# Gathers in the graph rounds: a wait for the second gather ahead in place of a memset between gathers

**Profiler page.** The page is one execution under the profiler, slowest core; times in us unless marked ns, Lnnn a source line. Parts: engine busy times, 40 slices in busy tenths (PEclk is TensorE's granted clock), DMA queues, the critical chain, the costliest instruction groups (busy, mean ns, idle before and its releaser), DMA issues. The chain is left out here.

```text
span 3546.5 us, 67171 instructions
## 1 busy us (share of the span) xinstructions
PE 3111.0 (88%) x24721; PEld 2700.6 (76%) x24721; DVE 1748.1 (49%) x5367; ACT 1285.3 (36%) x2184; POOL 2390.5 (67%) x3034
## 2 busy tenths in 40 slices
PE   1699998799699969986999988876999989999996
PEld 0477777687478847876787777765999989999996
DVE  6999993243423323345667566455433333333334
ACT  4555552000200000003666565543433333333334
POOL 3485654777677577755777777705777777777770
PEclk9699999999799979996999999976867677676765
DMA  4355555678567766761221221122222222222221
GB/s 153 139 190 182 188 189 200 220 274 278 182 220 273 267 200 215 276 229 36 48 48 46 44 47 44 37 88 76 46 45 45 46 46 45 45 46 46 45 45 31
DMA packets 163590, 436.03 MB, mean 123 GB/s; under 512 B 63497, under 2 KB 105650, under 8 KB 142918
## 3 DMA queue, kind: packets, MB, share of 16 engines
q1 hardware_dynamic: 91528, 303.37, 23.8%
q0 software_dynamic: 71744, 128.42, 15.4%
HBM read 338.11 MB, written 93.49 MB: 122 GB/s over the span
## 5 line engine op out<-in xcount | busy, mean ns | idle before, releaser
L1310 PE MATMUL ps<-arena 128*128 128x288 bf16 x7644 | 1103.6, 291 | 25.7 <-POOL arena L800 25.7
L1971 POOL DMA_INDIRECT arena<-table,idx_all x832 | 791.7, 952 | 357.5 <-issue 252.0
L822 POOL DMA_INDIRECT work_all<-parts_dram,idx_all x768 | 804.1, 1047 | 232.5 <-POOL pause L820 205.8
L1310 PEld LDWEIGHTS ps<-arena 128*128 128x128 bf16 x7644 | 766.2, 100 | 224.9 <-POOL arena L800 26.4
L1437 POOL DMA_INDIRECT arena<-table,idx_all x512 | 529.9, 1035 | 168.3 <-issue 154.8
L2144 PE MATMUL ps<-M,arena 96*128 96x96 f32 x1664 | 444.4, 367 | 31.3 <-DVE arena L2081 28.2
L2144 PEld LDWEIGHTS ps<-M,arena 96*128 96x128 f32 x1664 | 335.4, 250 | 33.0 <-issue 31.5
L1188 PE MATMUL ps<-arena,spare 128*128 128x245 bf16 x975 | 293.2, 308 | 28.3 <-ACT arena L878 18.2
L2075 DVE COPY arena<-ps 80x1024 bf16<-80x1024 bf16 x104 | 71.4, 687 | 494.3 <-PE ps L2130 494.3
L2146 PE MATMUL ps<-arena 80*128 80x96 bf16 x2496 | 304.2, 242 | 0.0
L878 ACT ACTIVATE arena<-ps 128x980 bf16<-128x980 f32 x234 | 231.4, 991 | 169.7 <-PE ps L1188 169.7
(11 more groups left out here) (382 smaller groups left out, 5261.3 us busy)
## 6 DMA issues: line engine op xcount, KB each, us to landing
arena<-blocks_dram SPq DMA_DIRECT2D x117, 1568.0 KB
blocks_dram<-arena SPq DMA_DIRECT2D x39, 1568.0 KB, 5.8
arena<-table,idx_all POOLq DMA_INDIRECT x1344
parts_dram<-arena SPq DMA_DIRECT2D x28, 504.0 KB, 3.1
work_all<-parts_dram,idx_all POOLq DMA_INDIRECT x768
ea_dram<-arena SPq DMA_DIRECT2D x1, 4992.0 KB, 13.3
TAB<-ea_dram SPq DMA_DIRECT2D x13, 384.0 KB, 3.8
arena<-ea_dram SPq DMA_DIRECT2D x1, 4992.0 KB, 15.5
```

Source lines behind the costliest of these rows:

```text
L822: eng.indirect_dma_start(out=gat_rows[kk % 3][:, u, :], out_offset=None, in_=parts_dram[:, :], in_offset=bass.IndirectOffsetOnAxis(ap=idx_ ...
L1310: last = nc.tensor.matmul(apply_ps[n % 2], blk[m % 3][:, b, :], Hs[:, b, :], start=b == 0, stop=b == NB - 1)
L1971: eng.indirect_dma_start(out=rows[g % NROW][:, u, :], out_offset=None, in_=table[:, :], in_offset=bass.IndirectOffsetOnAxis(ap=idx_all[:, ...
```

**Timings so far.**

| what | value |
|---|---|
| median of 3 runs | 3542.61 us (3535.13 to 3543.74) |
| the profiled execution: own time, span | 3548.32 us, 3546.5 us |
| busy over the span: PE, DVE, ACT, POOL | 88%, 49%, 36%, 67% |
| granted TensorE clock, mean | 0.853 |
| L822, the gathers of the rounds | 768, 804.1 us busy, first start at 148.0, last at 1556.3 |
| L820, the memsets between them | 764 |
| first block loads of round 3 | 926.68 us |
| stretch from 148 to 640 us, which holds round 1 | 492 us |
| DMA queues: hardware, software | 303.37 MB, 128.42 MB |

**Computes.**

```python
def _gcn_conv(x, src, dst, norm, W, b, n_nodes):          # layer 0, twice
    xw = x @ W
    msg = xw[src] * norm[:, None]
    agg = jax.ops.segment_sum(msg, dst, num_segments=n_nodes)
    return agg + b
def _mean_aggr(h, src, dst, num_nodes):                   # layer 1, twice
    msgs = h[src]
    summed = jax.ops.segment_sum(msgs, dst, num_segments=num_nodes)
    ...
...
x = _layernorm(x + _L0_gnn_ref(...), axis=-1)
x = _layernorm(x + _L1_gnn_ref(...), axis=-1)
x = _layernorm(x + _L2_gnn_ref(...), axis=-1)             # sums weighted by edge
x = _layernorm(x + _L3_gnn_ref(...), axis=-1)             # edge MLP, batch norm, sums
```

**Modification.** Before, GpSimd cleared a small tile ahead of each gather and waited for that memset. Now it waits, ahead of a gather, until the second gather ahead of it has landed. The landings are counted on two semaphores, one for the even and one for the odd gathers of a group (a DMA adds 16 when it lands), in place of one semaphore for each of the three buffers; TensorE waits for both counts. The stray loop's gathers and the waits for a free buffer stay as they were.

```diff
-        pause = sb("pause", [P, U])
...
-        got, paused = [sem(f"got{i}") for i in range(3)], sem("paused")
+        got = [sem("got_even"), sem("got_odd")]
...
                     if kk >= 3:
                         eng.wait_ge(applied, gather_end(kk - 3))
                     for u in range(U):
-                        if k or u:
-                            nc.gpsimd.memset(pause[:, :], 0.0).then_inc(paused, 1)
-                            eng.wait_ge(paused, kk * U + u - (r - 1))
+                        if kk or u >= 2:
+                            eng.wait_ge(got[u % 2], 16 * ((kk * U + u) // 2))
                         eng.indirect_dma_start(
                             out=gat_rows[kk % 3][:, u, :], out_offset=None, in_=parts_dram[:, :],
-                            in_offset=bass.IndirectOffsetOnAxis(ap=idx_all[:, GFIRST + k, u:u + 1], axis=0)).then_inc(got[kk % 3], 16)
+                            in_offset=bass.IndirectOffsetOnAxis(ap=idx_all[:, GFIRST + k, u:u + 1], axis=0)).then_inc(got[u % 2], 16)
...
                 def gathered_group(r, k, n):
                     kk = (r - 1) * NGATH + k
                     eng.wait_ge(gathot_up, kk + 1)
-                    eng.wait_ge(got[kk % 3], 16 * U * (kk // 3 + 1))
+                    eng.wait_ge(got[0], 16 * (U // 2) * (kk + 1))
+                    eng.wait_ge(got[1], 16 * (U // 2) * (kk + 1))
```

**Estimate beforehand.** TensorE set the end before; the two-in-flight limit on GpSimd's gathers was to take over in rounds 2 to 4, 60 us each, 180 in all: 3542.6 + 180, about 3720 us, range 3560 to 3900.

**Effect.** New time over old: 1.135, so slower.

The changed kernel takes 4017.9 us (median; 4004.81 to 4028.08) against 3539.74 us for the kernel before on the same chips: the ratio is 1.135, 95% interval 1.133 to 1.137. The forecast was 3720 us, slower, with a range up to 3900: the side was right, the size was not.

What follows compares the result with a forecast made beforehand.

Steps and rivals of the forecast that it cites:

- the pitch: GpSimd's time per gather in rounds 1 to 4: about half the start-to-landing time with two in flight, estimated at 1.85 us.
- the sign: Whole program: slower, given a chance of 0.78, against 0.1 for faster and 0.12 for within 0.3%.
- The removed memset: GpSimd ahead of each gather: removing it saves 0.39 us per gather, but that is not on the path.
- The loaded part: GpSimd's gathers while block loads are under way: 2.1 to 2.3 us each, taken as about half of a stretched round.
- The quiet pitch: GpSimd's gathers with no loads moving: 1.3 us each, half of a stray gather's 2.6 us.
- The slack: Round 3's body of 314 us, less 13 us for stray gathers, leaves 1.56 us per gather before GpSimd becomes the limit.
- a window of 492 us: Round 1, to the next round's start: it absorbs the same slower gather pitch, adding nothing to the forecast.
- The way named to the other side: Gathers beside block loads: landings in 2.6 us with two in flight, pitch 1.3 us, program 3530 us; faster given 0.1.

**Why the direction was right and the size wrong.**

The main cause of the slowdown, 478 us or 13.5%: each gather waits for the landing of the second one ahead, and a gather that meets one of the 1568 KB count matrices on its way lands only about when the matrix does, some 7 us after that was issued. So GpSimd issues its two gathers and then stands idle for 3.8 us on average and 5.5 us at most, 37 to 39 times in each of the four rounds. With no matrix loaded in rounds 2 to 4 the changed kernel took 3642.0 us, with half of each 3809.15 us, with all of each 4017.9 us. With three gathers in flight in place of two it took 3746.76 us, with four 3608.28 us, without the wait and without the memset 3525.5 us.

Point by point:

- That two in flight make the pitch about half the time from a gather's start to its landing was right, and so was the sign. The removed memset, 0.12 us and 0.27 us of wait each time, was held to be off the critical path: nearly so, taking it out alone made the kernel 0.3% faster.
- The step that failed is the pitch. The prediction took 1.3 us quiet, 2.1 to 2.3 us while matrices load, 1.85 us on the whole. Measured, rounds 2 to 4 took 432 to 439 us for 192 gathers; less 13 us for the stray ones that is 2.2 us each. The loaded part was too low, as it rested on two samples from the kernel before. One was a gather that took 4.6 us, but it had been issued 3.6 us after the load that it met. The other was a mean of 2.1 us over a group of eight, which was no landing time: GpSimd had issued the eight 1.3 to 2.2 us apart, and the last of them, issued 0.1 us before a load, took the 6.8 us until its reader started. That was the landing time beside a load, and it was in the trace of the kernel before:

```profile
972.62 0.95 POOL L822 DMA_INDIRECT work_all<-parts_dram,idx_all  x1 [0.27 <-POOL pause L820]
972.72 0.32 SPq L750 DMA_DIRECT2D arena<-blocks_dram  x1
...
979.38 0.88 PE L1236 MATMUL ps<-work_all,gathot 128*128 128x288 bf16 x3 [6.59 <-DMA work_all<-parts_dram,idx_all]
```

In the changed kernel two gathers caught by a transfer take 0.94 + 0.30 + 0.94 us and the long wait, which was 3.8 us on average: 6.0 us together, 3.0 each, and 3.5 each where the wait was 4.8. The quiet pitch was too low as well: in rounds without loads it was (312 - 13) / 192 = 1.56 us in place of 1.3, as GpSimd issues on 0.26 us or more after a landing and not every gather lands in 2.6 us. At 2.2 us in place of 1.85 us the three rounds get 192 x 0.35 x 3 = 202 us more than forecast.
- The slack was overrated. The prediction gave GpSimd 1.56 us a gather before it would set the round's length, from a stretch of 314 us that ended 26 us behind the last gather. In round 3 of the kernel before GpSimd waited 1.8 us for a free buffer in all; its 192 gathers spread over 286 us, (286 - 13) / 192 = 1.42 us each. That is 192 x 0.14 x 3 = 81 us more over the three rounds. At 1.56 us a gather, without loads, the start of one round to that of the next took 365 and 356 us where it was 332 and 340. With four gathers in flight a round's gathers took 317 us, and the program 3608 us: a round that is 31 us longer than before was not absorbed either.
- Round 1 was forecast to absorb the slower pitch, by a window of 492 us. The window was wrong: round 2's first gather had started at 596, not 640. Round 1's gathers took 376 us of the 448 and now take 447, and round 2 starts 47 us later, at 642.7. Round 1 did have slack, as GpSimd had waited 65.9 us there for a free buffer, but not enough. Stores of matrices hold gathers up as loads do: 39 long waits there.
- What the prediction left out: TensorE's clock. Its mean in the rounds fell from 0.96 or 0.97 to 0.82 to 0.84, and its busy time over the program rose by 106 us. This isn't a price of its own to be added to the gathers'. In rounds 2 to 4 GpSimd waited for a free buffer for 4.8, 0.8 and 1.1 us in all, so a slower TensorE did not hold the gathers back; and from a round's last gather to the next round's first it took 47 to 49 us, where it had been 72, 48 and 54. No run held the clock fixed, so a small share of its own is not excluded.
- The sum, on the two profiled executions: from the first gather of one round to the first of the next, round 1 grew by 47 us, rounds 2 and 3 by 149 and 146, and round 4 by 146 to its last gather, where nothing for round 1 and 60 for each other had been forecast. Behind the last gather of round 4 the changed kernel was 24.5 us quicker (1990.2 to 1965.7 us to the end). That makes the 463 us by which the span grew.
- The way named to the other side, that landings come in 2.6 us with two in flight even beside the loads, because the rest was queue behind other gathers, fell: with only two in flight, a gather that meets a load still took 5.2 us from its start in the median, and up to 7.4.

That the gathers stand behind the load's data, and don't share the engines with it, shows in the trace of the changed kernel: with two gathers issued 1 and 2 us after a load, the engines moved 1.38 MB of the load from 1.3 to 5.3 us behind its issue and nothing of the gathers, whose 64 packets followed when most of the load was through. Why the engines serve them in this order was not tested by a run of its own. The Trainium skill ("DMA: Bandwidth & Descriptors", the section on queues, rings and completion order) says that each engine takes its queues in turn and drains a whole packet of one, many descriptors, before it switches. If a matrix's share on one engine is one such packet, the gather's few rows stand behind the whole share, and the wait should shrink with the matrix. The measured waits agree: those over 1.9 us last 3.8 us on average with whole matrices and 2.5 us with half, and with none a wait lasts 2.4 us at most. No run here shows how large a packet in that sense is.

**What to carry to other kernels.**

A wait on a landing turns the longest latency, not the median, into the issue rate: size the number in flight so that it spans the longest landing, here some 7 us at 1.25 us an issue, so by this estimate six; four still left 61 us of waits a round. Better bound it by the buffers alone, as the kernel before did. A stream of small gathers beside large loads has two latencies; read both from the timeline before multiplying a mean. The time from the first of eight issues to their reader, divided by eight, is no landing time. And slack is read from how long the issuing engine waits for a free buffer, not from the length of the stretch: an engine that waits 1.8 us in 286 has next to none.

**What was not expected of the hardware.**

A gather of 128 rows of 576 B landed in 2.6 us from its start (median) when no load moved, and in 5.2 us when it met one transfer of 1568 KB, whose own time from issue to landing was 7.0 us; the DMA engines' mean share was only 0.51. Two gathers issued 1 and 2 us into such a transfer moved nothing until about 5 us into it. Stores to DRAM held gathers up as often as loads did, 39 long waits for 39 stores.
